# Output products of a gated delta-rule layer: block-diagonal P in one full-array product, or dense P in four row tiles

## The chip, the cores and the metric

The kernel runs on one core of one Trainium2 chip. The metric is the device time of one execution in microseconds (us). Times of parts come from the trace of one profiled execution.

## The reference

One decoder block over 16 sequences of 64 tokens with 256 features: a gated delta-rule attention with 16 key heads and 32 value heads of 128 (two value heads per key head), then a softmax mixing over a context, then a feed-forward part with ternary weights. Only the end of the attention matters here. Cut to it:

```python
def step(state, ts):
    q_t, k_t, v_t, g_t, b_t = ts
    state = state * g_t[..., None, None]
    kv_mem = jnp.einsum('bhk,bhkv->bhv', k_t, state)
    delta = b_t[..., None] * (v_t - kv_mem)
    state = state + jnp.einsum('bhk,bhv->bhkv', k_t, delta)
    o_t = jnp.einsum('bhk,bhkv->bhv', q_t, state)
    return (state, o_t)
_, core = lax.scan(step, state0, (qs, ks_, vs, ge, bs_))
core = core.transpose(1, 0, 2, 3).reshape(bs, s, VAL_DIM)
core = core * lax.rsqrt(jnp.mean(core * core, axis=-1, keepdims=True) + EPS)
core = core * (1.0 + norm_w)
core = core * jax.nn.silu(z)
return jnp.einsum('bsv,hv->bsh', core, W_out)
```

## The kernel before

The scan is not run token by token. Each sequence of 64 tokens is cut into two halves of 32, and within a step all sequences are worked on at once: four sequences by 32 tokens fill the 128 partitions (`QB` = 4 sequences, `QUADS` = 4 such groups). The outer loop goes over the 16 key heads (`NK`), one step `n` per head, with the two value heads of the head as `r` (`REP` = 2). A triangular system per head, sequence and half gives u1 (first half) and u2 (second half); the output is then the product of u with P, the decayed products of queries and keys.

The steps are staged in a software pipeline written out by hand. Each engine has a function `period(n, before, two)` that puts its instructions in a fixed order: the projections, the convolution and the norm of step n, the solve and the output products of step n-1 (`before`), and the output projection of step n-2 (`two`). Semaphores count the finished pieces; a wait stands ahead of the instruction that needs the piece, and everything behind it on that engine waits too.

TensorE's order in a period: `project(n, (2,))`, `values(before, (0, 1))` (transposes, L1072), `project(n, (3,))`, `values(before, (2, 3))`, `project(n, (4,))`, a quarter of `project_out(two)` (L1137), `project(n, (5,))`, another quarter, `sums(n)` (L1029, the squared norms of q and k), `project(n, (6, 7))`, `project_z(before, (0, 1))`, `keys_queries(n)` (L1056 and L1058, 32-column tiles), the rest of `project_out(two)`, `project_z(before, (2, 3))`, and `solve(before)`. `solve` holds u1 (L1084), the lower blocks (L1092), u2 (L1099), with `project` of the next step between them, and at its end the output products: L1113 (u1 with `p1`) and L1117 (u2 with `p2`). All projections run through `exact` (L999).

In the products before, `p1` and `p2` are block-diagonal: four sequences stand in four blocks of 32 rows, and the other entries are zero, set once by GpSimd at L358. One product takes all 128 rows and gives 256 columns (four sequences by 64 tokens) for the first half and 128 for the second. The four banks of `o_bank` hold one value head and half of the sequences each; `s_o` counts them one by one. ScalarE squares each bank (`square_out`, L533), VectorE multiplies it by the norm weight and by silu(z) (`gate_output`, L821), GpSimd adds the squares into `sqsum` (`sum_squares`, L393, two instructions a step). VectorE fills P in `p_blocks` (L792 and L794): 16 instructions a step on 32 partitions each, in part between the two heads' gates. The banks of `o_bank` are shared with `project` units 2 and 3 and with `values`, so these wait for the gates (`s_core`). The banks that `p_blocks` reads are shared with `project` unit 4, which waits for `s_p`.

VectorE's norm of q and k is `normalize` (L760), two instructions a step, behind ScalarE's L500. GpSimd's main work is the substitution in `substitute` (L375 and L377), which starts when `diagonal_blocks` (L769) has gone out to memory and come back as `sub_a`; then come `sum_squares` and `split` (L364). Its result returns by way of memory as `xinv`, which `solve` waits for. SyncE issues these transfers in a fixed order.

After the last step TensorE sums `sqsum` over the partitions (L1194) between two parts of `project_out`, and what follows (the mean square, the residual, the mixing, the feed-forward part) needs that sum.

Of the kernel before, what the change touches and what calls it, by code (L numbers as in the profile page):

```python
# [12 lines left out]
P = 128  # L13
# [12 lines left out]
BANK = 512  # L26
# [37 lines left out]
def program(nc, io):  # L64
    with ExitStack() as ctx:
# [27 lines left out]
        p1 = sb("p1", [P, REP, QUADS, QB * SEQ])  # L93
        p2 = sb("p2", [P, REP, QUADS, P])
# [44 lines left out]
        sb("spare", [P, 2 * TOK])  # L139
        hid_hi, hid_lo = (sb(n, [P, FF // P, TOK], F32R) for n in ("hid_hi", "hid_lo"))  # L140
# [13 lines left out]
        result = p1[:].rearrange("p a b c -> p (a b c)").rearrange("p (t d) -> p t d", d=D)  # L154
# [12 lines left out]
        kq2v = kq2[:, 0:QUADS * 2 * HALF].rearrange("p (g c t) -> p g c t", g=QUADS, c=2)  # L167

# [85 lines left out]
        def _(sp):  # L254
# [30 lines left out]
            def tail_loads():  # L285

                sp.wait_ge(s_p, 16 * NK)
# [67 lines left out]
        def _(pool):  # L355
            nc.gpsimd.memset(xinv[:], 0.0).then_inc(s_xfree, 32)
            for tile in (p1, p2, a21[0], a21[1]):
                nc.gpsimd.memset(tile[:], 0.0).then_inc(s_zero, 1)  # L358
# [41 lines left out]
            pool.wait_ge(s_zero, 5)  # L400
# [5 lines left out]
        def _(act):  # L406
# [109 lines left out]
            def copy_first(n):  # L516
                for r in range(REP):
                    act.wait_ge(s_u1, n.lin(2, r + 1))
                    if n.at_least(1):
                        act.wait_ge(s_o, n.lin(4))  # L520
# [7 lines left out]
            def square_out(n):  # L528
                for u in range(4):
                    act.wait_ge(s_o, n.lin(4, u + 1))  # L530
                    if n.at_least(1):
                        act.wait_ge(s_sqs, n.lin(2, u // 2 - 1))
                    nc.scalar.activation(osq[:, u // 2, (u % 2) * BANK:(u % 2 + 1) * BANK], o_bank[u][:],  # L533
                                         ACT.Square).then_inc(s_osq, 1)

            def copy_values(n, units):
                for u in units:
                    half, r = u // 2, u % 2
                    act.wait_ge(s_vt, n.lin(4, u + 1))
                    if n.at_least(1):  # L540
                        act.wait_ge(s_o, n.lin(4))
# [92 lines left out]
        def _(dve):  # L634
# [150 lines left out]
            def p_blocks(n, r, seqs):  # L785

                dec = decay[:, n.lin(1), r]
                if n.at_least(1):
                    dve.wait_ge(s_o, n.lin(4, 2 * r - 2))
                for b in seqs:  # L790
                    rows = slice(b * HALF, (b + 1) * HALF)
                    nc.vector.tensor_tensor(p1[rows, r, :, b * SEQ:(b + 1) * SEQ], kq1v[rows, :, 0],  # L792
                                            dec[rows, :, 0:2 * HALF], ALU.mult).then_inc(s_p, 1)
                    nc.vector.tensor_tensor(p2[rows, r, :, rows], kq2v[rows, :, 0],  # L794
                                            dec[rows, :, 2 * HALF:], ALU.mult).then_inc(s_p, 1)
# [16 lines left out]
            def gate_output(n, r):  # L812
                norm = w_out[n.slot][:, WO:WO + REP]
                dve.wait_ge(s_nw, n.lin(1, 1))
                if n.at_least(1):
                    dve.wait_ge(s_op, n.lin(4))
                for u in (2 * r, 2 * r + 1):
                    h = u % 2
                    dve.wait_ge(s_osq, n.lin(4, u + 1))
                    dve.wait_ge(s_zs, n.lin(4, u + 1))  # L820
                    nc.vector.scalar_tensor_tensor(  # L821
                        core[:, r, h * BANK:(h + 1) * BANK], o_bank[u][:], norm[:, r:r + 1],
                        z[:, r, h * BANK:(h + 1) * BANK], ALU.mult, ALU.mult).then_inc(s_core, 1)
# [8 lines left out]
            def period(n, before=None, two=None):  # L832
                convolve(n, 1)
                if not n.at_least(1):
                    finish_decays(0)
                    dve.wait_ge(s_zero, 5)
# [14 lines left out]
                if before is None:  # L851
                    for r in range(REP):
# [459 lines left out]
```

## Time and profile before

| what | value |
|---|---|
| median of 3 runs | 907.27 us |
| lowest and highest run | 904.92 and 933.09 us |
| span of the profiled execution, first to last instruction | 933.3 us |
| TensorE busy, its weight loads | 810.4 us (87%), 641.7 us (69%) |
| VectorE, ScalarE, GpSimd busy | 714.1 us (77%), 557.9 us (60%), 529.0 us (57%) |

The profiled execution's own time is that of the slowest run, so its span is longer than the median. Busy time of TensorE counts pipelined matmuls, whose ends are modelled. The head loop takes most of the span, up to about 770 us; the part after the loop takes the rest. In the timeline a row gives the start and the length in us, the engine, the line, the operation, what is written and read, and in square brackets the idle time in front with what ended it; rows that follow each other with one form are merged (x2, x8).

### The profile page before, as it was taken

What the parts mean: (1) busy time and instruction counts of PE and PEld (TensorE: products, weight loads), DVE (VectorE), ACT (ScalarE), POOL (GpSimd) and SP (SyncE); (2) the same over time, 40 slices, a digit from 0 to 9 for tenths busy, and PEclk for the clock granted to TensorE, in tenths of its full rate; (3) what the DMA queues carried; (4) which work ended last, traced back from release to release, by engine and by line L of the source; (5) the groups of instructions that cost most, each with busy time, mean ns of one, the idle gap of its engine ahead of it and who ended that gap; (6) DMA issues with size and microseconds to landing.
All of it is one profiled execution on the core that took longest, in us unless ns stands there. A gap on an engine that the chain in (4) does not pass through costs nothing. (4 is left out here: it accounts for less than half of the span.)

```text
span 933.3 us, 16302 instructions
## 1 busy us (share of the span) xinstructions
PE 810.4 (87%) x4818; PEld 641.7 (69%) x4818; DVE 714.1 (77%) x1254; ACT 557.9 (60%) x967; POOL 529.0 (57%) x1058
## 2 busy tenths in 40 slices
PE   5958788989898989898989898989898999476978
PEld 5535375868686868685868686868686868374558
DVE  4998968777777777777777777777777776758884
ACT  4777648394848574848394848394848384122552
POOL 4515848585858585757484858584858574820000
PEclk9989989999999999999999999999999999887979
DMA  4002041313131313131313131313131212710001
GB/s 131 11 0 58 12 103 29 86 35 81 34 79 34 79 34 79 34 79 34 79 34 79 25 88 34 79 34 79 24 89 34 58 35 64 229 18 0 1 1 46
DMA packets 119810, 50.38 MB, mean 54 GB/s; under 512 B 104672, under 2 KB 109024, under 8 KB 119392
## 3 DMA queue, kind: packets, MB, share of 16 engines
q1 hardware_dynamic: 119776, 49.96, 22.5%
q8 instruction: 17, 0.28, 0.1%
q14 instruction: 17, 0.14, 0.0%
HBM read 40.51 MB, written 9.44 MB: 54 GB/s over the span
## 5 line engine op out<-in xcount | busy, mean ns | idle before, releaser
L375 POOL TENSOR_TENSOR sub_t<-sub_a,sub_x 128x126 f32<-128x126 f32 (+22 forms) x496 | 187.3, 378 | 210.8 <-DMA sub_a<-scr_a 173.2
L752 DVE SCALAR_TENSOR_TENSOR arena<-bank,w_tap,arena 128x504 f32<-128x504 f32 (+2 forms) x384 | 253.9, 724 | 14.6 <-ACT arena L466 13.6
L377 POOL TENSOR_TENSOR sub_x<-sub_x,sub_t 128x126 f32<-128x126 f32 (+22 forms) x496 | 190.9, 385 | 38.9
L999 PE MATMUL bank<-x_hi,w_split 128*128 128x512 f32 x512 | 190.3, 420 | 9.3 <-DVE p L794 5.3
L1137 PE MATMUL bank<-w_out,core 128*128 128x256 f32 x512 | 131.0, 409 | 1.6 <-DVE core L821 1.5
L760 DVE TENSOR_TENSOR arena<-arena 128x1024 f32<-128x1024 f32 x32 | 85.8, 2720 | 54.9 <-ACT arena L500 54.9
L999 PEld LDWEIGHTS bank<-x_hi,w_split 128*128 128x128 f32 x512 | 98.1, 192 | 41.7 <-ACT arena L494 10.8
L1137 PEld LDWEIGHTS bank<-w_out,core 128*128 128x128 f32 x512 | 104.0, 206 | 20.3 <-DVE core L821 1.7
L466 ACT ACTIVATE arena<-bank,w_tap 128x512 f32<-128x512 f32 x128 | 85.7, 685 | 53.5 <-PE bank L999 53.4
L506 ACT ACTIVATE z<-bank 128x512 f32<-128x512 f32 x64 | 36.6, 597 | 109.3 <-PE bank L999 109.1
L999 PE MATMUL bank<-x_lo,w_split 128*128 128x512 f32 x256 | 101.4, 396 | 0.0
L393 POOL TENSOR_TENSOR sqsum<-sqsum,osq 128x1024 f32<-128x1024 f32 x32 | 85.2, 2662 | 14.3 <-ACT osq L533 12.9
L999 PE MATMUL bank<-x_hi,wz_split 128*128 128x512 f32 x256 | 87.2, 402 | 0.7 <-ACT decay L442 0.7
L805 DVE SCALAR_TENSOR_TENSOR vt<-bank,vt 128x512 f32<-128x512 f32 x32 | 22.1, 692 | 82.8 <-PE bank L1092 82.1
L1113 PE MATMUL bank<-p,u 128*128 128x256 f32 x256 | 76.4, 380 | 0.0
L1056 PE MATMUL bank<-arena 128*32 128x128 f32 x512 | 28.7, 308 | 51.2 <-DVE arena L760 50.9
L364 POOL TENSOR_TENSOR w_split<-w_raw,w_split 128x1024 fp32r<-128x1024 f32 x16 | 47.7, 2981 | 35.4 <-ACT w_split L453 26.7
L533 ACT ACTIVATE osq<-bank 128x512 f32<-128x512 f32 x64 | 38.2, 598 | 45.8 <-PE bank L1117 45.8
L1029 PE MATMUL bank<-arena,consts 128*128 128x512 f32 x128 | 58.3, 595 | 4.5 <-ACT arena L488 4.5
L792 DVE TENSOR_TENSOR p<-bank,decay 32x256 f32<-32x256 f32 x128 | 53.7, 419 | 3.5
L999 PEld LDWEIGHTS bank<-x_hi,wz_split 128*128 128x128 f32 x256 | 48.1, 188 | 11.6 <-ACT decay L442 1.5
L1056 PEld LDWEIGHTS bank<-arena 128*32 128x32 f32 x512 | 14.3, 115 | 60.3 <-DVE arena L760 49.2
(147 smaller groups left out, 1590.4 us busy)
## 6 DMA issues: line engine op xcount, KB each, us to landing
w_raw<-in_w_qkv SPq DMA_DIRECT2D x16, 512.0 KB, 4.8
sub_a<-scr_a SPq DMA_DIRECT2D x32, 256.0 KB, 3.7
w_out<-in_w_out SPq DMA_DIRECT2D x16, 257.0 KB, 4.2
wz_raw<-in_w_z SPq DMA_DIRECT2D x16, 256.0 KB, 3.6
sub_x<-in_eye SPq DMA_DIRECT2D x16, 256.0 KB, 2.8
scr_a<-a_diag SPq DMA_DIRECT2D x16, 256.0 KB, 3.4
scr_x<-sub_x SPq DMA_DIRECT2D x32, 128.0 KB, 2.8
xinv<-scr_x SPq DMA_DIRECT2D x64, 64.0 KB, 2.2
```

The lines of the kernel that those rows point to most:

```text
L364: nc.gpsimd.tensor_tensor(w_split[:, 1], w_raw[:], w_split[:, 0], ALU.subtract).then_inc(s_wlo, 1)
L375: nc.gpsimd.tensor_tensor(sub_t[:, 0:c, 0:r], a_col, x_row, ALU.mult).then_inc(s_sub, 1)
L377: nc.gpsimd.tensor_tensor(sub_x[:, 0:c, s + 1:], sub_x[:, 0:c, s + 1:], sub_t[:, 0:c, 0:r], ALU.subtract).then_inc(s_sub, 1)
L393: nc.gpsimd.tensor_tensor(sqsum[:], sqsum[:], osq[:, r], ALU.add).then_inc(s_sqs, 1)
L466: nc.scalar.activation(conv_dst[blk][:, h * BANK:(h + 1) * BANK], conv_bank[u][:], ACT.Copy, scale=w_tap[n.slot][:, blk * TAPS + 3:blk * T ...
L752: ins = nc.vector.scalar_tensor_tensor(out, pre, w_tap[n.slot][:, blk * TAPS + tap:blk * TAPS + tap + 1], out, ALU.mult, ALU.add)
L760: nc.vector.tensor_tensor(qk[part], qk[part], rn[part], ALU.mult).then_inc(s_qkn, 1)
L792: nc.vector.tensor_tensor(p1[rows, r, :, b * SEQ:(b + 1) * SEQ], kq1v[rows, :, 0], dec[rows, :, 0:2 * HALF], ALU.mult).then_inc(s_p, 1)
L999: ins = mm(out, split[:, a, col(kc)], x[:, kc, x_cols], start=(k == 0), stop=(k == len(terms) - 1))
L1029: mm(pj[u][:], ones, rn[:, u // TH, (u % TH) * BANK:(u % TH + 1) * BANK], start=True, stop=True).then_inc(s_ss, 1)
L1113: ins = mm(out, u1[:, r, q], p1[:, r, q], start=True, stop=False)
L1137: ins = mm(bank[:, g * D:(g + 1) * D], core[:, r, t * P:(t + 1) * P], w_out[n.slot][:, r * D:(r + 1) * D], start=(r == 0), stop=(r == REP ...
```

## The change

Three things are done.

- The output products run in four row tiles. P is dense: `p1` is 128 x (2, 4, 64) and `p2` is 128 x (2, 4, 32), and each sequence's 32 rows are one tile with its own product and its own bank: `o_bank` now holds one sequence of each group per bank. There are 64 products of 32 rows in place of 16 of 128 rows. They start when both copies of u2 are there, and `s_o` is raised once, behind the last product.
- VectorE fills P in two instructions on 128 partitions. All gates come ahead of them. `square_out`, `gate_output` and `sum_squares` go by sequence instead of by head, and both instructions of `sum_squares` wait for all four squares.
- The norm weight is multiplied into the output weights in `right_side` (two instructions more), so the gate is a product of two tensors.

`result` gets room of its own, and two memsets of GpSimd are left out.

```diff
-        p1 = sb("p1", [P, REP, QUADS, QB * SEQ])
-        p2 = sb("p2", [P, REP, QUADS, P])
+        p1 = sb("p1", [P, REP, QUADS, SEQ])
+        p2 = sb("p2", [P, REP, QUADS, HALF])
...
+        result = sb("result", [P, TILES, D])
...
+        def by_seq(ap):
+            return ap.rearrange("p c (g b t) -> p b c g t", g=QUADS, b=QB)
+
+        osqv = osq[:].rearrange("p c t -> p (c t)").rearrange("p (b c u) -> p b c u", b=QB, c=REP)
...
-                sp.wait_ge(s_p, 16 * NK)
+                sp.wait_ge(s_p, 2 * NK)
...
-            for tile in (p1, p2, a21[0], a21[1]):
+            for tile in (a21[0], a21[1]):
...
                 for r in range(REP):
-                    pool.wait_ge(s_osq, n.lin(4, 2 * r + 2))
+                    pool.wait_ge(s_osq, n.lin(4, 4))
                     if r or n.at_least(1):
                         pool.wait_ge(s_sqs, n.lin(2, r))
-                    nc.gpsimd.tensor_tensor(sqsum[:], sqsum[:], osq[:, r], ALU.add).then_inc(s_sqs, 1)
+                    total = sqsum[:].rearrange("p (g b t) -> p b g t", g=QUADS, b=QB)
+                    nc.gpsimd.tensor_tensor(total, total, osqv[:, :, r].rearrange("p b (g t) -> p b g t", t=SEQ),
+                                            ALU.add).then_inc(s_sqs, 1)
...
             def square_out(n):
-                for u in range(4):
-                    act.wait_ge(s_o, n.lin(4, u + 1))
-                    if n.at_least(1):
-                        act.wait_ge(s_sqs, n.lin(2, u // 2 - 1))
-                    nc.scalar.activation(osq[:, u // 2, (u % 2) * BANK:(u % 2 + 1) * BANK], o_bank[u][:],
+                act.wait_ge(s_o, n.lin(1, 1))
+                if n.at_least(1):
+                    act.wait_ge(s_sqs, n.lin(2))
+                for b in range(QB):
+                    nc.scalar.activation(osqv[:, b].rearrange("p c u -> p (c u)"), o_bank[b][:],
                                          ACT.Square).then_inc(s_osq, 1)
...
-            def p_blocks(n, r, seqs):
+            def p_blocks(n):
...
+                nc.vector.tensor_tensor(p1[:], kq1v[:, :, 0].unsqueeze(1).broadcast_to([P, REP, QUADS, SEQ]),
+                                        dec[:, :, :, 0:2 * HALF], ALU.mult).then_inc(s_p, 1)
+                nc.vector.tensor_tensor(p2[:], kq2v[:, :, 0].unsqueeze(1).broadcast_to([P, REP, QUADS, HALF]),
+                                        dec[:, :, :, 2 * HALF:], ALU.mult).then_inc(s_p, 1)
...
             def right_side(n):
...
+                dve.wait_ge(s_nw, n.lin(3, 1))
+                for r in range(REP):
+                    part = w_out[n.slot][:, r * D:(r + 1) * D]
+                    nc.vector.tensor_scalar(part, part, norm[:, r:r + 1], None, ALU.mult).then_inc(s_nw, 1)
...
+                dve.wait_ge(s_zs, n.lin(4, 4))
+                for b in range(QB):
+                    dve.wait_ge(s_osq, n.lin(4, b + 1))
+                    nc.vector.tensor_tensor(by_seq(core[:])[:, b], o_bank[b][:].rearrange("p (c g t) -> p c g t", c=REP, g=QUADS),
+                                            by_seq(z[:])[:, b], ALU.mult).then_inc(s_core, 1)
...
                 if before is not None:
-                    gate_output(before, 0)
-                    p_blocks(n, 0, (0, 1, 2))
-                    gate_output(before, 1)
-                    p_blocks(n, 0, (3,))
-                    p_blocks(n, 1, range(QB))
+                    gate_output(before)
+                p_blocks(n)
...
+                pe.wait_ge(s_p, n.lin(2, 2))
+                pe.wait_ge(s_zs, n.lin(4, 2))
+                pe.wait_ge(s_r2, n.lin(2, 2))
+                pe.wait_ge(s_u2c, n.lin(2, 2))
+                out = [bank[:].rearrange("p (c g t) -> p c g t", c=REP, g=QUADS) for bank in o_bank]
+                blocks = [(r, q, b) for r in range(REP) for q in range(QUADS) for b in range(QB)]
+                for r, q, b in blocks:
+                    rows = slice(b * HALF, (b + 1) * HALF)
+                    ins = mm(out[b][:, r, q], u1[rows, r, q], p1[rows, r, q], start=(r == q == 0), stop=False,
+                             tile_position=(b * HALF, 0), skip_group_check=True)
...
+                for r, q, b in blocks:
+                    rows = slice(b * HALF, (b + 1) * HALF)
+                    ins = mm(out[b][:, r, q, HALF:], u2[rows, r, q], p2[rows, r, q], start=False,
+                             stop=(r == REP - 1 and q == QUADS - 1), tile_position=(b * HALF, 0), skip_group_check=True)
+                ins.then_inc(s_o, 1)
...
             def project_out(n, units=range(4), final=False):
 
+                pe.wait_ge(s_nw, n.lin(3, 3))
```

## Rows read from the trace of the kernel before

**Rows 1.** Waits of the whole span: who waited for whom, us, times, longest

```profile
DVE vt L805 <- PE bank L1092: 82.1, 26, 7.2
PE bank L1056 <- DVE arena L760: 50.9, 24, 6.5
```

**Rows 2.** Timeline of VectorE at L760, some steps: start, length, idle before

```profile
94.05 2.58 DVE L760 TENSOR_TENSOR arena<-arena 128x1024 f32<-128x1024 f32 x2 [4.00 <-ACT arena L500]
...
155.46 6.46 DVE L760 TENSOR_TENSOR arena<-arena 128x1024 f32<-128x1024 f32 x2 [2.81 <-ACT arena L500]
...
531.85 4.55 DVE L760 TENSOR_TENSOR arena<-arena 128x1024 f32<-128x1024 f32 x2 [3.70 <-ACT arena L500]
...
576.25 6.01 DVE L760 TENSOR_TENSOR arena<-arena 128x1024 f32<-128x1024 f32 x2 [3.69 <-ACT arena L500]
...
623.80 6.75 DVE L760 TENSOR_TENSOR arena<-arena 128x1024 f32<-128x1024 f32 x2 [3.71 <-ACT arena L500]
```

**Rows 3.** Timeline of GpSimd at L393 in three of these steps

```profile
529.57 5.75 POOL L393 TENSOR_TENSOR sqsum<-sqsum,osq 128x1024 f32<-128x1024 f32 x2
...
575.47 5.71 POOL L393 TENSOR_TENSOR sqsum<-sqsum,osq 128x1024 f32<-128x1024 f32 x2
...
621.31 4.87 POOL L393 TENSOR_TENSOR sqsum<-sqsum,osq 128x1024 f32<-128x1024 f32 x2
```

**Rows 4.** Stretches: length, busy PE, PEld, DVE, ACT, POOL, clock, DMA share, GB/s

```profile
536.40:576.20 39.80, 39.19 (x234) 32.41 (x235) 30.22 (x58) 25.88 (x47) 25.70 (x64) 1.00 0.20 53
582.30:623.80 41.50, 41.01 (x234) 33.72 (x235) 30.25 (x58) 24.45 (x43) 27.39 (x65) 0.96 0.22 55
```

**Rows 5.** Timeline of TensorE from the output products to unit 4

```profile
459.29 0.60 PE L1113 MATMUL bank<-p,u 128*128 128x256 f32 x2
...
464.31 0.38 PE L1117 MATMUL bank<-p,vt 128*128 128x128 f32 x2
464.45 0.48 PE L999 MATMUL bank<-x_hi,w_split 128*128 128x512 f32 x1
...
467.23 0.48 PE L999 MATMUL bank<-x_hi,w_split 128*128 128x512 f32 x1
...
468.69 1.03 PE L1072 MATMUL bank<-consts,arena 128*128 128x128 f32 x8
470.11 0.50 PE L999 MATMUL bank<-x_hi,w_split 128*128 128x512 f32 x1 [0.38 <-DVE p L794]
```

**Rows 6.** Timeline of ScalarE: the second copy of u2, the fourth square

```profile
459.49 0.59 ACT L526 COPY vt<-bank 128x512 f32<-128x512 f32 x1 [0.31 <-PE bank L1099]
...
464.73 0.60 ACT L533 ACTIVATE osq<-bank 128x512 f32<-128x512 f32 x1 [0.64 <-PE bank L1117]
```

**Rows 7.** Groups by line and form: count, busy us, mean ns, idle before

```profile
L792 DVE TENSOR_TENSOR p<-bank,decay 32x256 f32<-32x256 f32 x128 | 53.7, 419 | 3.5
L830 DVE TENSOR_TENSOR attn<-bank,attn 128x512 f32<-128x512 f32 x64 | 41.4, 683 | 9.4 <-PE bank L1137 8.9
L794 DVE TENSOR_TENSOR p<-bank,decay 32x128 f32<-32x128 f32 x128 | 35.4, 277 | 0.0
L398 POOL TENSOR_TENSOR core<-osq,consts 128x512 f32<-128x512 f32 x4 | 5.9, 1507 | 7.6 <-DVE osq L683 7.6
```

**Rows 8.** Timeline of TensorE: first half of the key-query products, column tiles

```profile
439.12 0.45 PE L1056 MATMUL bank<-arena 128*32 128x128 f32 x8 [1.87 <-DVE arena L760]
...
439.70 0.34 PE L1058 MATMUL bank<-arena 128*32 128x64 f32 x8
```

**Rows 9.** Timeline behind the last solve: products, GpSimd's last addition, its sum

```profile
828.00 0.60 PE L1113 MATMUL bank<-p,u 128*128 128x256 f32 x2
...
834.12 2.35 POOL L393 TENSOR_TENSOR sqsum<-sqsum,osq 128x1024 f32<-128x1024 f32 x1 [0.26 <-ACT osq L533]
...
836.71 1.84 PE L1194 MATMUL bank<-consts,sqsum 128*128 128x1 f32 x16
```

**Rows 10.** Timeline of TensorE: start of the first solve

```profile
119.95 3.78 PE L1084 MATMUL bank<-vt,xinv 128*128 128x128 f32 x16 [6.25 <-DMA xinv<-scr_x]
```

More of the change, by code:

```diff
@@ L519, in copy_first @@
                     if n.at_least(1):
-                        act.wait_ge(s_o, n.lin(4))
+                        act.wait_ge(s_o, n.lin(1))
                     nc.scalar.copy(u1[:, r].rearrange("p q d -> p (q d)"), sv[r][:]).then_inc(s_u1c, 1)
@@ L783, in lower_blocks @@
                         dec[rows, :, :, HALF:2 * HALF], ALU.mult).then_inc(s_a21, 1)
-            def p_blocks(n, r, seqs):
-                dec = decay[:, n.lin(1), r]
+            def p_blocks(n):
+                dec = decay[:, n.lin(1)]
                 if n.at_least(1):
[L789 to L795, printed above, removed]
+                    dve.wait_ge(s_o, n.lin(1))
+                nc.vector.tensor_tensor(p1[:], kq1v[:, :, 0].unsqueeze(1).broadcast_to([P, REP, QUADS, SEQ]),
+                                        dec[:, :, :, 0:2 * HALF], ALU.mult).then_inc(s_p, 1)
+                nc.vector.tensor_tensor(p2[:], kq2v[:, :, 0].unsqueeze(1).broadcast_to([P, REP, QUADS, HALF]),
+                                        dec[:, :, :, 2 * HALF:], ALU.mult).then_inc(s_p, 1)
             def right_side(n):
@@ L835, in period @@
                     finish_decays(0)
-                    dve.wait_ge(s_zero, 5)
+                    dve.wait_ge(s_zero, 3)
                 convolve(n, 2)
@@ L850, in period @@
                     right_side(before)
-                if before is None:
-                    for r in range(REP):
-                        p_blocks(n, r, range(QB))
                 split_z(n)
@@ L874, in _ @@
             ternary(1)
-            for r in range(REP):
-                gate_output(Step(NK - 1), r)
+            gate_output(Step(NK - 1))
             add_out(Step(NK - 1), (0, 1), last_bank)
@@ L1011, in project @@
                         if n.at_least(1):
-                            pe.wait_ge(s_p, n.lin(16))
+                            pe.wait_ge(s_p, n.lin(2))
                     elif n.at_least(2):
@@ L1101, in solve @@
                     ins.then_inc(s_u2, 1)
-                for u in range(4):
-                    r, h = u // 2, u % 2
-                    pe.wait_ge(s_p, n.lin(16, 8 * r + 8))
-                    if u < 2:
-                        pe.wait_ge(s_zs, n.lin(4, u + 1))
-                    else:
-                        pe.wait_ge(s_u2c, n.lin(2, u - 1))
-                    for g in range(2):
-                        q = 2 * h + g
-                        out = o_bank[u][:, g * QT:(g + 1) * QT]
-                        ins = mm(out, u1[:, r, q], p1[:, r, q], start=True, stop=False)
-                        if u == 0 and g == 0:
-                            ins.then_inc(s_xfree, 32)
-                        pe.wait_ge(s_u2c, n.lin(2, r + 1))
-                        ins = mm(out.rearrange("p (b t) -> p b t", t=SEQ)[:, :, HALF:], u2[:, r, q],
-                                 p2[:, r, q].rearrange("p (b t) -> p b t", t=HALF), start=False, stop=True)
-                    ins.then_inc(s_o, 1)
+                pe.wait_ge(s_p, n.lin(2, 2))
[8 more added lines that the diff above has]
+                             tile_position=(b * HALF, 0), skip_group_check=True)
+                    if (r, q, b) == (0, 0, 0):
+                        ins.then_inc(s_xfree, 32)
+                for r, q, b in blocks:
[3 more added lines that the diff above has]
+                ins.then_inc(s_o, 1)
             def project_out(n, units=range(4), final=False):
+                pe.wait_ge(s_nw, n.lin(3, 3))
                 for u in units:
@@ L1186, in _ @@
             pe.wait_ge(s_wts, 2)
-            pe.wait_ge(s_p, 16 * NK)
+            pe.wait_ge(s_p, 2 * NK)
             mm(kq1[:, 0:2], ones, wsum[:, 0:2], start=True, stop=True).then_inc(s_wtq, 2)
```

18 lines of the change are left out of this document (4 added, 14 removed).

## The prediction

> **What bounds the kernel now.** I read the waits first, then the timeline of one step of the head loop, then the stretches with their clock. TensorE works almost without a gap from one step to the next, except in one place: `keys_queries` (L1056) waits for the norm of q and k on VectorE (L760), 50.9 us in all [rows 1]. The reader should see that this norm, two instructions (halves) of 128x1024, takes 2.58 us where GpSimd runs only small instructions (step 1), but 4.55, 6.01 and 6.75 us in later steps [rows 2]. There GpSimd runs the two additions of `sum_squares` (L393) at the same time [rows 3]. Norm and addition take turns: a half of the norm that meets an addition runs only behind it.
>
> Two lengths make a step. From the end of one norm (531.85 + 4.55 = 536.40) to the start of the next (576.25) it is 39.85 us; from 582.26 to 623.80 it is 41.54. The second stretch has a granted clock of 0.96 against 1.00 [rows 4]: TensorE stood idle longer in front of it, and some of it ran at 1.2 GHz instead of 2.4; this costs 1.7 us. `sum_squares` starts 39.07 us after the norm's end (536.40 to 575.47), and 39.05 (582.26 to 621.31): its chain (GpSimd's substitution behind two DMAs) hangs on the norm before, not on TensorE's products. So the next norm begins 0.8 us after `sum_squares` without the drop and 2.3 to 2.7 us after with it, and its length follows from that: 2.28 us (531.85 less 529.57) gives 4.55, since one half slips in between the two additions; 2.49 us (623.80 less 621.31) gives 6.75, since both halves wait. The edge lies at about 2.4, one addition. Of the norms of steps 2 to 15 five are long (first and last: 155.46 and 623.80), four near 5.9, five near 4.5; the ten steps from 155.46 to 623.80 take 46.83 us each [rows 2]. A step is thus 39.85 + norm + perhaps 1.7, and a change on TensorE's line counts twice: directly, and by where it puts the norm against `sum_squares`.
>
> **The change on TensorE's line.** The products of a step run from 459.29 to the last pass at 464.31 + 0.38 = 464.69; the next projection, `project(n, (2,))`, starts at 464.45 with no wait, and `project(n, (4,))` at 470.11 after 0.38 us for `p_blocks` [rows 5]. From there on nothing changes, so I ask when `project(n, (4,))` starts.
>
> Start: all products now wait for both copies of u2; the second ends at 459.49 + 0.59 = 460.08 [rows 6], so they begin near 460.14 (0.05 for a handoff: the square at 464.73 follows 464.69 by 0.04). That is 0.85 us of new idle time.
>
> Length X: 64 products of 32 rows, each two passes (fp32 products stand as two in the trace), are 128 weight loads of 128 columns and 128 short streams. No row shows row tiles. One load: 16 loads with streams of one column take 1.84 us [rows 9], (1.84 - 0.25) / 15 = 0.11 each; a full-array pass that loads 128 and streams 128 columns also takes (1.03 - 0.27) / 7 = 0.11 (468.69, [rows 5]), so load and stream overlap. Streams: 64 columns 0.055, 32 columns 0.027. Below: the loads cost nothing, and four tiles stream at once, 16 x 0.055 + 16 x 0.027 = 1.3 us. Above: loads go one by one, 128 x 0.11 = 14.1. Nearest row: `keys_queries` in four column tiles puts 32 passes between 439.12 and 440.04 [rows 8]; one by one they would need 16 x 0.11 + 16 x 0.055 = 2.6 us, less the last one's 0.2 of drain it took 0.7. Four tiles do run abreast, in loads and streams. I take that: 32 loads per tile x 0.11 = 3.5, and X = 3.5; last end 460.14 + 3.5 + 0.2 = 463.86.
>
> The Trainium skill (TensorE: Matmul & The Clock Gate, Part 3, "What overlaps and what doesn't") says that a load overlaps matmuls in flight only where the row groups differ. The full-array rows above show overlap on the same rows, against it; by the rule load and stream in one tile would take turns and X would be 3.5 + 1.3 = 4.8.
>
> Behind it: squares and gates ran under the products; now all come after the single `s_o`. Square 0.60 from 463.90, gate as a TENSOR_TENSOR of 128x512 from PSUM 0.68 [rows 7] to 465.22, and `project(n, (2,))` starts at 465.27, 0.82 later than before. It takes 1.46 (467.23 to 468.69), to 466.73; the later gates end 0.6 to 0.7 apart, the fourth by 467.26, so `values` waits about 0.1; 8 passes x 0.11, the second projection at 467.7, then 1.46 and again 8 passes: `project(n, (4,))` at 470.0. `p_blocks` is gone from this line: 8 x 0.419 + 8 x 0.277 = 5.6 us become two instructions, about 0.68 and 0.41 by rows of like size, done at 468.4. So 470.0 against 470.11: the shift is -0.1 us, with X at 3.5; in general X - 3.65.
>
> Free edits: the two TENSOR_SCALARs of 128x256 in `right_side`, under 0.68 us each, lie in VectorE's wait for L1092, 82.1 us over 32 instructions [rows 1]; without that cover they would cost up to 1.4 us a step. The memsets left out stand on GpSimd before anything waits. In step 0 `p_blocks` ends 4 us earlier, but `solve(0)` waits 6.25 us for xinv [rows 10], so nothing comes of it. `project_out`'s wait for the scaled weights is one step old when it is read. SyncE's new count of `s_p` has the same meaning.
>
> Tail: the last `sum_squares` began under the products and ended at 834.12 + 2.35 = 836.47, just ahead of L1194 [rows 9]. Now both additions follow the fourth square. The last products start at 828.0; by the working above (0.85, X, drain, four squares) the fourth square ends 7.0 us later, at 835.0, two additions end near 839.8, and L1194, which the rest of the kernel waits for, comes 3.1 us late.
>
> **Sum.** Direct: 14 steps (`solve` 0 to 13) x -0.1 = -1.5. Norm: starts 2.3 to 2.7 us after `sum_squares` move 0.1 earlier, across the edge for perhaps two of the five long ones, 2.2 us each: -4. Tail +3. Together -2.5 on the profiled 933.3. That execution is the slowest of the three runs, 26 us over the median of 907.27; I scale: 930.8 / 933.3 x 907.27 = 905.
>
> **Rivals.**
> 1. Slower: loads of row tiles go one by one, X = 14.1, shift +10.4. The norm then misses `sum_squares` altogether: 39.85 + 10.4 + 2.58 = 52.8 a step, 6.0 x 14 + 3 = +87, 992 us. Against it are the column tiles; for it, that each load brings 128 columns and not 32. The shorter norm absorbs much: 39.85 + 2.58 leaves 4.4 us free, so it costs over 2% only from a shift of about 5.5, X = 9.2.
> 2. Load and stream take turns (the rule above): X = 4.8, shift +1.15. After a drop the norm starts 3.6 after `sum_squares`, waits 1.3 for its end, and takes 3.6 in place of 6.75: 41.54 + 1.15 + 3.6 = 46.3, -0.5 x 14 + 3 = -4, 903 us. The same holds if TensorE's clock falls behind the products (1.7 a step).
> 3. Faster: X of 2 or less, shift -1.65. After a drop the norm starts 0.8 behind (6.0), else ahead of `sum_squares` (one half waits, 4.55): (41.54 - 1.65 + 6.0 + 39.85 - 1.65 + 4.55) / 2 = 44.3, -35 + 3, 876 us. The 0.11 of a load speaks against it.
> 4. `sum_squares` slows, since it now writes `sqsum` in pieces of 64: between 2.35 us [rows 9] and, by L398's 1507 ns for 512 elements with broadcast inputs [rows 7], 3.0. I take 2.4, as the simple form is the same instruction. At 3.0 both halves wait 0.6 longer, 1.0 to 1.2 a step: +16 + 4, about 926 us.
>
> **Chances.** Forecast 0.46, rival 2 0.20, rival 1 0.14, rival 3 0.06, rival 4 0.14. Forecast and rival 2 may still land in other norms: all long and all with drops would be (6.75 + 1.7 - 46.83 + 39.85) x 14 = +21, with the tail 931 us scaled; all short without drops would save far more than 2%. So they give 0.08 faster, 0.54 same, 0.04 slower; rival 4 0.08 same, 0.06 slower. Faster 0.14, same 0.62, slower 0.24, at 2%, about what a measurement of this kernel can tell from no change. The range, 885 to 931, leaves out rivals 1 and 3; the forecast alone has 889 to 925.
>
> **What would show it.** Row-tiled products taking about 3.7 us from first to last; a TensorE wait of about 1.4 us before `project(n, (2,))`; no wait for `p_blocks` before `project(n, (4,))`; norm plus `sum_squares` still colliding, a step within 46 to 47.5; L1194 about 3 us later against the last `solve`. Products of over 9 us, or additions near 3 us, would make it wrong; so would a norm that stays clear of `sum_squares` in most steps.

## The result and the profile after

| what | before | after |
|---|---|---|
| median | 907.27 us (three runs), 918.33 us (with a fourth, 929.38) | 938.84 us |
| lowest and highest run | 904.92 and 933.09 us | 936.55 and 944.17 us |
| profiled span | 933.3 us | 937.2 us |
| granted clock, 140 to 785 us | 0.98 | 0.93 |

The changed kernel takes 1.037 times as long as the kernel before (95% interval 1.029 to 1.045), above the range of 885 to 931. The ratio takes the executions of before near 905 us and leaves out those near 930; the profile ahead of the prediction is of one of the latter, and why there are two kinds is the first finding below.

Against that profile the change looks almost harmless: 937.2 against 933.3 us of span. One step of TensorE after (it answers to [rows 5]):

```profile
456.34 2.01 PE L1113 MATMUL bank<-p,u 32*128 32x64 f32 x64 [0.77 <-ACT vt L535]
458.15 1.97 PE L1119 MATMUL bank<-p,vt 32*128 32x32 f32 x64
461.63 0.80 PE L1001 MATMUL bank<-x_hi,w_split 128*128 128x512 f32 x1 [1.51 <-DVE core L831]
...
464.35 1.91 PE L1074 MATMUL bank<-consts,arena 128*128 128x128 f32 x8
...
468.62 0.47 PE L1001 MATMUL bank<-x_hi,w_split 128*128 128x512 f32 x1
```

The products take 456.34 to 460.12, 3.8 us, and `project(n, (2,))` waits 1.5 us, as forecast. But the first pass of that projection takes 0.80 us, not 0.48, and unit 4 starts at 468.62, 12.3 us behind the first product. The stretches of the same step (length, busy PE, PEld, DVE, ACT, POOL, clock, DMA share, GB/s) show why, and the last row is the whole loop:

```profile
456.40:460.10 3.70, 3.70 (x128) 3.60 (x128) 1.44 (x3) 0.00 (x0) 3.09 (x8) 0.99 0.00 0
460.20:466.80 6.60, 5.17 (x16) 4.39 (x17) 3.41 (x6) 3.15 (x7) 5.58 (x14) 0.50 0.00 0
140.00:785.00 645.00, 592.41 (x5139) 491.60 (x5137) 426.38 (x670) 419.27 (x711) 425.35 (x907) 0.93 0.25 56
```

From the products' end on, TensorE runs at 1.2 GHz for 6.6 us. In some steps the clock falls while the products still run, and then they take up to 5.1 us. This is such a step, the products and then the stretch of their second part:

```profile
410.10 2.01 PE L1113 MATMUL bank<-p,u 32*128 32x64 f32 x64 [0.77 <-ACT vt L535]
411.91 3.32 PE L1119 MATMUL bank<-p,vt 32*128 32x32 f32 x64
```

```profile
412.40:415.20 2.80, 2.80 (x55) 2.69 (x52) 0.00 (x0) 0.00 (x0) 2.37 (x6) 0.50 0.00 0
```

VectorE's norms and GpSimd's additions after, in the steps that answer to [rows 2] and [rows 3]:

```profile
158.91 4.65 DVE L770 TENSOR_TENSOR arena<-arena 128x1024 f32<-128x1024 f32 x2 [3.70 <-ACT arena L509]
...
390.05 3.79 DVE L770 TENSOR_TENSOR arena<-arena 128x1024 f32<-128x1024 f32 x2 [3.70 <-ACT arena L509]
...
437.69 2.37 DVE L770 TENSOR_TENSOR arena<-arena 128x1024 f32<-128x1024 f32 x2 [3.71 <-ACT arena L509]
...
759.82 4.54 DVE L770 TENSOR_TENSOR arena<-arena 128x1024 f32<-128x1024 f32 x2 [3.70 <-ACT arena L509]
```

```profile
386.70 4.92 POOL L401 TENSOR_TENSOR sqsum<-sqsum,osq 128x1024 f32<-128x1024 f32 x2
...
432.92 4.92 POOL L401 TENSOR_TENSOR sqsum<-sqsum,osq 128x1024 f32<-128x1024 f32 x2
```

Every norm from step 2 on still starts behind `sum_squares` (here 3.35 and 4.8 us), but so far behind that it collides less: 3.87 us a norm over steps 2 to 14 against 5.77 before. Steps 2 to 15 take (759.82 - 158.91) / 13 = 46.22 us; before, (763.51 - 155.46) / 13 = 46.77. So the loop lost nothing against the profiled execution; the start lost 3.5 us (158.91 against 155.46), and the part from the norm of step 15 on lost 7.6 (937.2 - 759.82 against 933.3 - 763.51). The groups by form and the waits after:

```profile
L401 POOL TENSOR_TENSOR sqsum<-sqsum,osq 128x1024 f32<-128x1024 f32 x32 | 80.4, 2513 | 20.0 <-ACT osq L543 18.5
L831 DVE TENSOR_TENSOR core<-bank,z 128x512 f32<-128x512 f32 x64 | 39.7, 682 | 56.3 <-ACT osq L543 56.3
```

```profile
PE bank L1058 <- DVE arena L770: 26.9, 19, 6.5
PE bank L1001 <- DVE core L831: 20.6, 14, 1.5
PE bank L1113 <- ACT vt L535: 12.3, 16, 0.8
```

### The profile page after: what moved, and what is told of

Its sections match the earlier page's. It is cut to its first block and busy times, and to the rows that moved or that the text cites. A ratio compares the mean times of both kernels' runs of the same rounds, so it can differ in the third digit from the quotient of the medians.

```text
span 937.2 us, 18873 instructions
## 1 busy us (share of the span) xinstructions
PE 812.3 (87%) x6354; PEld 651.6 (70%) x6354; DVE 630.7 (67%) x1062; ACT 551.6 (59%) x967; POOL 519.5 (55%) x1056
## 5 line engine op out<-in xcount | busy, mean ns | idle before, releaser
L382 POOL TENSOR_TENSOR sub_t<-sub_a,sub_x 128x126 f32<-128x126 f32 (+22 forms) x496 | 182.1, 367 | 197.8 <-DMA sub_a<-scr_a 160.3
L1001 PE MATMUL bank<-x_hi,w_split 128*128 128x512 f32 x512 | 206.1, 452 | 25.1 <-DVE core L831 20.6
L384 POOL TENSOR_TENSOR sub_x<-sub_x,sub_t 128x126 f32<-128x126 f32 (+22 forms) x496 | 196.6, 396 | 38.9
L1001 PEld LDWEIGHTS bank<-x_hi,w_split 128*128 128x128 f32 x512 | 107.8, 211 | 58.9 <-DVE core L831 22.3
L1001 PE MATMUL bank<-x_lo,w_split 128*128 128x512 f32 x256 | 109.6, 428 | 0.0
L770 DVE TENSOR_TENSOR arena<-arena 128x1024 f32<-128x1024 f32 x32 | 61.2, 1952 | 56.1 <-ACT arena L509 56.1
L401 POOL TENSOR_TENSOR sqsum<-sqsum,osq 128x1024 f32<-128x1024 f32 x32 | 80.4, 2513 | 20.0 <-ACT osq L543 18.5
L831 DVE TENSOR_TENSOR core<-bank,z 128x512 f32<-128x512 f32 x64 | 39.7, 682 | 56.3 <-ACT osq L543 56.3
L552 ACT COPY vt<-bank 128x512 f32<-128x512 f32 x64 | 35.4, 589 | 49.8 <-PE bank L1074 49.8
L1001 PEld LDWEIGHTS bank<-x_lo,w_split 128*128 128x128 f32 x256 | 54.2, 212 | 7.9
L839 DVE TENSOR_TENSOR attn<-bank,attn 128x512 f32<-128x512 f32 x64 | 41.4, 683 | 19.2 <-PE bank L1140 18.7
```

What stands on the lines that cost most here:

```text
L382: nc.gpsimd.tensor_tensor(sub_t[:, 0:c, 0:r], a_col, x_row, ALU.mult).then_inc(s_sub, 1)
L384: nc.gpsimd.tensor_tensor(sub_x[:, 0:c, s + 1:], sub_x[:, 0:c, s + 1:], sub_t[:, 0:c, 0:r], ALU.subtract).then_inc(s_sub, 1)
L401: nc.gpsimd.tensor_tensor(total, total, osqv[:, :, r].rearrange("p b (g t) -> p b g t", t=SEQ), ALU.add).then_inc(s_sqs, 1)
L770: nc.vector.tensor_tensor(qk[part], qk[part], rn[part], ALU.mult).then_inc(s_qkn, 1)
L831: nc.vector.tensor_tensor(by_seq(core[:])[:, b], o_bank[b][:].rearrange("p (c g t) -> p c g t", c=REP, g=QUADS), by_seq(z[:])[:, b], ALU.m ...
L839: nc.vector.tensor_tensor(out, bank[u][:], out, ALU.add).then_inc(s_opa, 1)
```

## Experiments

All times are medians; steps, clocks and rows are of each run's own trace.

**1. The kernel before, again (unchanged).**

> The kernel before, unchanged: its three times stood at 905, 907 and 933 us, and the only trace is of the 933. Both theories below need a trace of the shorter execution. If the 28 us lie in TensorE's clock, a trace near 905 us shows a granted clock of 0.98 or more, no half-clock stretch behind the norm (L760) in steps 3 to 14, norms of 4.5 to 4.6 us and steps of 44.4 us (the length that the undropped steps of the 933 us trace have); 13 steps x 2.4 = 31 less. If the 28 us lie elsewhere (a slower chip, the start or the tail), the steps stay near 46.8 us and the half-clock stretches are there again.

Measured: 906.21 to 935.9 us in four executions; the trace has a span of 905.0. The norm and GpSimd's next addition in one step:

```profile
465.10 2.43 DVE L760 TENSOR_TENSOR arena<-arena 128x1024 f32<-128x1024 f32 x2 [3.69 <-ACT arena L500]
```

```profile
468.91 4.85 POOL L393 TENSOR_TENSOR sqsum<-sqsum,osq 128x1024 f32<-128x1024 f32 x2
```

The order is turned round: the norm runs ahead of `sum_squares`, free of it, in steps 2 to 13, and steps take about 44 us (44.63 over all, as the last two steps fall back; in step 14 the norm starts at 687.53, the addition at 687.48). So the 28 us between executions go with an order. Neither theory of my expectation had named it: the norms take 2.4 us, not 4.5. The clock follows the order: in the 933 us trace nine half-clock stretches of 3.4 us stand behind norms, while here the loop has two. In these two traces the orders part in step 2: there the norm starts 0.3 us behind the addition in the 933 us trace (155.46 and 155.15) and 1.3 us ahead of it in this one (155.50 and 156.82). In the changed kernel it starts 2.2 us behind (158.91 and 156.74).

These two traces are the two ends: of 65 executions of this kernel on record beside the runs, 20 lie below 908 us, 24 above 930 and 21 between. Those between may lose the short order earlier in the loop than this one did; none of them was traced.

**2. What lowers the clock.** Edits of the changed kernel: full-array products in place of the two loops over row tiles, with every wait kept (each sequence then gets the sum over four, so this kernel does not give the layer's output); and dense matmuls that nobody reads, three behind the products, or these and two in front.

```diff
-                for r, q, b in blocks:
...
+                        ins = mm(dst, u1[:, r, q], p1[:, r, q].unsqueeze(1).broadcast_to([P, QB, SEQ]), start=True, stop=False)
+                        ins = mm(dst[:, :, HALF:], u2[:, r, q], p2[:, r, q].unsqueeze(1).broadcast_to([P, QB, HALF]),
+                                 start=False, stop=True)
```

```diff
+                        ins = mm(kq2[:, 2 * P:], ident, consts[:, 0:2 * P], start=True, stop=True)
...
                 ins.then_inc(s_o, 1)
+                fill(3).then_inc(s_fill, 1)
```

> After the change, with the products as eight pairs of full-array matmuls of 128 rows as the kernel before had them (the values are wrong: each sequence gets the sum over four). All waits, the dense P, the single s_o, squares and gates stay as in the changed kernel, so the idle times before and behind the products stay, and only the row tiles go. Theory A (the sparse row-tiled stream lets TensorE's clock fall behind the products): no half-clock stretch starts at the products' end, granted clock 0.96 or more; the products take 5.4 instead of 3.8 us, a step 39.85 + 1.55 + 4.5 = 45.9 us, 920 to 932 us in all. Theory B (the idle times of 0.85 us before and 1.5 us behind the products let it fall): the half-clock stretches of 6.8 us stay behind the products, granted clock about 0.91, and the longer products come on top, 14 x 1.6 = 22 us less what the norm absorbs: 945 to 960 us.

> After the change, with three full-array matmuls of 128x256 that nobody reads (written to the unused half of the second key-query bank) behind the products, 6 passes x 0.22 = 1.3 us in TensorE's 1.5 us wait for the first gate; the 0.85 us before the products stay idle. Theory A (the sparse products themselves): the half-clock stretches stay, behind the products or a little later, 930 to 945 us. Theory B (the idle time): most or all half-clock stretches behind the products go, each step loses about 2.6 us of half-clock time (6.8 us of stretch less 1.5 of idle, halved), part of it taken back by the norm: 900 to 915 us.

> As the run with three full-array matmuls behind the products, and two more (0.87 us) in the 0.85 us in front of them, so that TensorE has no idle time from the solve to the next projection. Theory A: the half-clock stretches stay, 930 to 945 us. Theory B: none stays behind the products, granted clock 0.97 or more, 895 to 910 us.

Measured: 940.63, 945.11 and 961.02 us. The times settle nothing: the first lies between the two ranges expected, the second just above that of theory A, the third above both. The granted clock in the traces does. With full-array products the same waits stand around them, and no half-clock stretch follows in any of 14 steps; this run's timeline of TensorE and the stretch behind the products:

```profile
456.67 0.67 PE L1116 MATMUL bank<-p,u 128*128 128x256 f32 x2 [0.77 <-ACT vt L535]
...
463.64 0.50 PE L1001 MATMUL bank<-x_hi,w_split 128*128 128x512 f32 x1 [1.49 <-DVE core L831]
...
468.19 0.48 PE L1001 MATMUL bank<-x_hi,w_split 128*128 128x512 f32 x1
```

```profile
462.20:469.00 6.80, 5.36 (x32) 4.60 (x33) 4.83 (x9) 5.13 (x10) 5.76 (x14) 1.00 0.00 0
```

With both fills there is no idle time, and the clock still falls right behind the row tiles (timeline, then stretches):

```profile
471.82 1.03 PE L1110 MATMUL bank<-consts 128*128 128x256 f32 x4
472.78 2.01 PE L1122 MATMUL bank<-p,u 32*128 32x64 f32 x64
474.62 2.04 PE L1128 MATMUL bank<-p,vt 32*128 32x32 f32 x64
476.59 2.93 PE L1110 MATMUL bank<-consts 128*128 128x256 f32 x6
```

```profile
472.80:476.30 3.50, 3.50 (x129) 3.50 (x128) 1.46 (x3) 0.00 (x0) 2.95 (x8) 1.00 0.00 0
476.40:479.60 3.20, 3.20 (x15) 2.60 (x12) 2.18 (x4) 2.06 (x4) 2.68 (x7) 0.50 0.02 5
```

Counting stretches that begin during the products or within 2.5 us of their end, there are 14 in 14 steps of the changed kernel, most of 6.8 us, 10 with the fill behind, 10 with both fills, most of 3.4, and none with full-array products. So it is the row-tiled stream that takes the clock down, and with the idle time it does so more often and for longer. Whether that is the 32 rows, the short streams or the number of instructions was not separated.

But the loss is not the clock alone: without these stretches, at a clock of 0.98 over the loop as in the profile before, the time stayed at 940.63, in the longer order (norm of step 2 at 159.34, steps of 46.08). The longer products are in that time too, so it is no price of the clock; experiment 4 has one. The times of the fills say little, as TensorE stalled behind them for no cause that the profile shows (24.2 us in five waits with both fills).

**3. The order held fast.** One wait on GpSimd, in every step but the last, or in step 1 alone:

```diff
                 if before is not None:
+                    if not n.last():
+                        pool.wait_ge(s_qkn, n.lin(2, 4))
                     sum_squares(before)
```

> The kernel before with one wait more on GpSimd: the two additions of sum_squares of step n start only when the norm of step n + 2 is done (the norm that runs beside them), in every step but the last. Theory R (the order of norm and sum_squares decides): the repeated kernel before ran 905 us with the norm ahead of sum_squares (norm 2.43 us, steps of 43.1 to 45.3) and 933 us with it behind (norm up to 6.75, steps 46.8), so with the order fixed no execution is near 930: 895 to 908 us in every round, no half-clock stretch behind the norm. Theory K (the order only follows from a slower clock or chip): executions near 930 us remain, and the added wait costs up to 13 x 3 us where sum_squares is made late.

> The changed kernel with the same one wait more on GpSimd (sum_squares behind the norm that runs beside it). In the trace of the changed kernel every norm from step 2 on starts 2.2 to 4.8 us behind sum_squares, as in the 933 us trace of before. Theory R (the change is slower because its steps always fall into that order): norms of 2.4 us, TensorE without a wait for them, steps of 44 to 44.6 us in place of 46.2, 13 x 1.7 = 22 to 29 less: 908 to 918 us. Theory C (the half-clock stretches behind the row-tiled products cost it, whatever the order): they stay, about 2.6 us each, on a TensorE line that the norm no longer waits on: steps of 46 us or more, 930 to 945 us.

> The changed kernel with that wait in step 1 alone: only the sum_squares of step 0 is held back until the norm of step 2 is done; it runs once. If the order, once taken, keeps itself (Theory R: in the 905 us trace sum_squares delays GpSimd's next part and so the next sum_squares by as much), the norms of steps 2 to about 12 run ahead of sum_squares and the time is within 10 us of the run with the wait in every step. If each step finds its order anew (Theory C, or the changed kernel's own lengths), step 3 or 4 is back at norms of 3.5 us and more behind sum_squares: 930 to 940 us.

Measured: the kernel before 903.72 us, all ten runs between 895 and 908, none near 930; the changed kernel 916.73 (914 to 920); with the wait once 936.33. The order alone is worth 22 us to the changed kernel. The rest, 13 us, is its own: TensorE waits for no norm any more and is slow on its own line, 44.6 us in most steps, with the half-clock stretch at the products in 14 of 14.

GpSimd shows that the wait does different things in the two. In the kernel before no addition waits for the norm in the traced execution: it keeps the order by itself. In the changed kernel all 14 do, 3.3 to 7.2 us each, 77.8 us in all:

```profile
430.16 4.84 POOL L403 TENSOR_TENSOR sqsum<-sqsum,osq 128x1024 f32<-128x1024 f32 x2 [5.59 <-DVE arena L772]
```

What keeps the order in the kernel before stands, as the rows have it, in SyncE's queue. This is the kernel before with the wait; its norm ended at 422.65 and a_diag was ready at 425.9:

```profile
423.76 1.27 SPq L326 DMA_DIRECT2D scr_x<-sub_x  x2
427.33 1.93 SPq L331 DMA_DIRECT2D xinv<-scr_x  x4
...
430.27 0.38 SPq L302 DMA_DIRECT2D scr_a<-a_diag  x1
...
433.88 1.13 SPq L309 DMA_DIRECT2D sub_a<-scr_a  x2
```

The substitution of the step before ends just behind the norm, so its result goes out first and the store of a_diag waits 4.4 us. The next substitution, and the next `sum_squares`, come that much later: about 45 us behind the norm instead of 39. With the single wait in the changed kernel the substitution had ended 5 us ahead of the norm's end, the store (165.67) found the queue empty, and the order was lost in the next step (the addition at 202.12, the norm at 204.57). My expectation that the order would keep itself was wrong, by these rows for that reason. So the late norm of step 2 does not by itself give the changed kernel the longer order: put right there, the order was lost a step later, and with the wait in every step the additions stand ready more than 5 us too early in most steps, long after the start.

**4. What is left is the clock.** Full-array products as in 2 and the wait as in 3.

> The run with full-array products in place of the row-tiled ones (the values are wrong: each sequence gets the sum over four), and with sum_squares behind the norm as in the two runs that fixed the order. With the order fixed the changed kernel took 916.7 us and the kernel before 903.7; in the former TensorE waits for no norm and no xinv, and its step is 44.57 us, of which 6.8 us lie at half clock behind the products (1.5 of them idle, so 2.65 us lost). Theory C2 (in this order the half clock is what is left of the loss): without it the line is 44.57 - 2.65 + 1.6 (longer products) = 43.5 us, under the 44.1 of the kernel before in this order: 902 to 910 us. If the waits of 0.85 and 1.5 us alone make the rest, the longer products come on top: 920 to 935 us.

Measured: 905.42 us, steps of 43.80, full clock from 140 to 740 us. The waits of 0.77 and 1.5 us are those of the 916.73 us run and the products are longer; the clock makes up for that and for 11 us more. (As in 2, each sequence gets the sum over four.)

**5. The waits taken away.** Two buffers of P, made early; the key-query banks take the place of the sv banks; `values` moves ahead of `project(n, (2,))`.

```diff
-        o_bank = [pj[2], pj[3], *sv]
+        o_bank = [pj[2], pj[3], kq1, kq2]
...
                 lower_blocks(n)
+                p_blocks(n)
...
                     if (r, q, b) == (0, 0, 0):
                         ins.then_inc(s_xfree, 32)
+                pe.wait_ge(s_u2c, n.lin(2, 2))
```

> The changed kernel with sum_squares behind the norm, and with the waits around the products taken away by buffers: P has two buffers and is made right after lower_blocks, so the key-query banks are free before the products and take the place of the sv banks; the first half of the products then waits for no copy of u2, and the transposes of values (8 passes, 0.9 us) move into the wait for the first gate. Theory R with a full clock: TensorE saves the 0.85 us in front, 0.9 of the 1.5 behind, and the products are 3.8 in place of 5.2 as before: about 1.3 us a step less than the kernel before in its shorter order, 885 to 898 us. Theory C: the row-tiled stream still brings half-clock stretches of 6.8 us, 2.6 to 3.4 a step: 915 to 930 us.

> The kernel with two buffers of P, without the wait that puts sum_squares behind the norm. In the run with it, the additions began 2.8 to 6.2 us after the norm's start and the norm takes 2.5, so the wait was never what held them. If the length of TensorE's line decides the order (the changed kernel's 42.2 us from norm to norm is too long, this one's 39.2 to 40.8 in steps without a wait is not), it takes the shorter order by itself: 904 to 910 us in all rounds, norms of 2.5 us. If the order needs the wait: executions of 920 us and more.

> The kernel with two buffers of P once more, for one look beside the others of this chip: 904 to 910 us, TensorE waiting about 40 us in all for xinv.

Measured: 906.09 us with the wait of 3, 908.02 without it (905 to 910 in ten runs), 908.79 for the former once more (SyncE still stores a_diag in it, whatever its label says). The order needs no wait here: without it the norms take 2.4 to 2.6 us in every step, and the norm of step 2 starts at 153 us. That came as expected if the length of TensorE's line decides the order. The first time lies between the two ranges expected (885 to 898 and 915 to 930): nothing is gained on the kernel before in that order, and TensorE waits 47.5 us in all for xinv: the loop of substitution and SyncE's queue, 44.1 us a step, is the bound.

**6. That loop made shorter.** The store of a_diag goes from SyncE's queue to ScalarE's, sub_a is loaded ahead of wz_raw; all with the wait of 3.

```diff
                 silu(n, 5)
+                act.wait_ge(s_ad, n.lin(2, 2))
+                if n.at_least(1):
+                    act.wait_ge(s_ain, n.lin(48))
+                nc.scalar.dma_start(scr_a.rearrange("g b s t -> (b s) g t"),
+                                    a_diag[:].rearrange("p h r q t -> p (h r q) t")).then_inc(s_aout, 16)
```

> The kernel before with sum_squares behind the norm, and with the store of a_diag taken from SyncE's queue to ScalarE's (issued after the silu of units 4 and 5), the load of sub_a ahead of that of wz_raw. In the fixed order the kernel before has steps of 44.1 us, and two lines run close together: GpSimd's substitution (29.1 us) plus 14.9 us from its end to the next one's start, in which SyncE's queue sends scr_x, xinv and sub_x before it stores a_diag (6.5 us after the substitution's end, though a_diag is done 1 us after it); and TensorE, which waits 1.5 to 2 us a step for xinv. Theory L (that loop is the bound in this order): sub_a comes 3.5 to 4 us earlier, TensorE's own 39.85 + 2.45 = 42.3 us become the step, 13 x 1.8 = 23 us less: 876 to 888 us. If TensorE's line is the bound already: 898 to 908 us.

> The changed kernel with sum_squares behind the norm and the store of a_diag on ScalarE's queue, as the kernel before ran it in 876.5 us. With the order fixed alone the changed kernel took 916.7 us and TensorE waited for neither norm nor xinv: its line of 44.57 us was the step already. So the earlier store should give it nothing: 910 to 918 us, steps of 44.6, and the change costs 34 to 42 us in this frame (per step: 0.77 and 1.5 idle, 2.65 of half clock, less 1.6 of shorter products and 0.4 of the wait for p_blocks = 2.9; 14 x 2.9 = 41). If part of its loss was still the loop of GpSimd: under 905 us.

> The kernel with two buffers of P (row tiles without the waits around them), sum_squares behind the norm, and now the store of a_diag on ScalarE's queue (the run labelled e11 did not have that). Without the loop of GpSimd its step is TensorE's line: the shortest fixed parts of the run with SyncE's store were 38.9 to 39.3 us, plus 2.45 for the norm: 41.3 to 41.8 against 42.40 of the kernel before in this frame, 8 to 14 us less in 13 steps, 862 to 870 us with the clock as it was in those steps. If TensorE, now without waits for xinv, still falls to half clock for 3.4 us in each step, 1.7 a step come on top: 875 to 890 us.

> The kernel before in the frame of 876.5 us (sum_squares behind the norm, the store of a_diag on ScalarE's queue), with the norm weight alone moved as the change does it: two TENSOR_SCALARs scale w_out in VectorE's wait, and the gates are TENSOR_TENSORs without it. I costed this at nothing: 874 to 879 us. If the two instructions (0.62 us for both) stand in the way of the right sides, up to 14 x 0.6 = 8 more: 882 to 886.

| in this frame | median us | step us | clock in the loop |
|---|---|---|---|
| kernel before | 876.50 | 42.40 | 1.00 |
| norm weight alone moved | 875.04 | 42.26 | 1.00 |
| changed kernel | 916.94 | 44.82 | 0.92 |
| two buffers of P | 869.31 | 41.80 | 0.99 |

In the first three TensorE's line is now the step, so the change shows its whole price: 40 us. In the last TensorE still waits for xinv, 20.5 us in eight waits against 14.0 in two in the first. With the waits around the products gone the change is a gain of 6 to 7 us (866.87 to 872.57 us against 872.91 to 878.28 in the two kernels with full-array products), the fastest kernel here. It takes 0.962 (0.957 to 0.966) of the kernel before without this frame, and the frame alone gives 0.968. No run has two buffers of P with full-array products, so how much of the gain is the row tiles' own is not shown. Its products, without the wait in front and with 0.50 us of the one behind:

```profile
420.08 1.95 PE L1104 MATMUL bank<-vt,xinv 128*128 128x128 f32 x16
421.96 2.01 PE L1116 MATMUL bank<-p,u 32*128 32x64 f32 x64
423.80 1.94 PE L1123 MATMUL bank<-p,vt 32*128 32x32 f32 x64
425.66 1.09 PE L1077 MATMUL bank<-consts,arena 128*128 128x128 f32 x8
427.25 0.50 PE L1004 MATMUL bank<-x_hi,w_split 128*128 128x512 f32 x1 [0.50 <-DVE core L834]
```

Here a half-clock stretch follows the products in 3 of 14 steps, of 3.4 us each, and in 7, 5 and 5 of 14 in the three traces of 5. Row tiles with both waits around them lost the clock in every step, without them only in some; what decides in the single step stays open.

## Why the prediction was wrong

**The scaling, the step that failed first.** "I scale: 930.8 / 933.3 x 907.27 = 905" took the 26 us between the executions as a factor that the changed kernel would share. They go with two orders of norm and `sum_squares`; the profile showed one, and the repeated run showed the other at the time of the two shorter runs. Left unscaled, the 930.8 would have been 8 us short of the 938.97 profiled. The changed kernel takes the order of the profile, by its times in every run: with the wait of experiment 3 its additions stand ready 3.3 to 7.2 us before the norm is done, in every step. That order costs it 938.84 - 916.73 = 22 of the 34 us by which it missed the forecast.

**The shift of unit 4, -0.1 us.** At full clock the rule was right: from the first product to unit 4 the forecast is 470.0 - 460.14 = 9.86 us with X = 3.5, so 11.56 with the X of 5.2 of full-array products, and the run with them has 468.19 - 456.67 = 11.52. With row tiles it is 468.62 - 456.34 = 12.28. The missing 2.4 us are the half clock: 6.8 us less 1.5 idle, halved, is 2.65, in this step. I had it as one sentence of rival 2 ("The same holds if TensorE's clock falls behind the products (1.7 a step)"), too small and with the loss absorbed. Absorbed it was, in the profile's order: norms 1.9 us shorter, steps 46.22 where rival 2 had 46.3. In the other order nothing absorbs it: 916.73 against 905.42, 11 us.

**What held.** X: 3.8 us with the drain where 3.7 was forecast, in the steps in which the clock holds until the end; that fits loads in four tiles abreast. The Trainium skill (TensorE: Matmul & The Clock Gate, Part 3, "What overlaps and what doesn't") lets a load overlap matmuls in flight only in other row groups; by that X would be 4.8. The rows are against it. The wait in front, 0.77 where 0.85 was forecast; the wait behind, 1.5 for 1.4; the gate, 682 ns for 683; `sum_squares`, 2513 ns a piece where 2.4 and at most 3.0 was forecast, so rival 4 did not come. The norm weight is free (875.04 against 876.50). The signs that I had named came: products, waits, a step of 46.22 us, a sum 3 to 4 us late. None of them looked at the clock, at the start or at the other order.

**The tail, +3.1 us.** From the first product to L1197 it is 837.87 - 826.08 = 11.8 us against 8.7 in [rows 9], 3.1 more, and the 0.77 in front comes on top: 3.9 where 3.1 was forecast for both. And the sum and the rest of `project_out` run at half clock, 3.58 us in place of 1.84 and 7.63 in place of 5.43. After, then before:

```profile
826.08 2.01 PE L1113 MATMUL bank<-p,u 32*128 32x64 f32 x64 [0.77 <-ACT vt L535]
...
834.19 3.75 PE L1140 MATMUL bank<-w_out,core 128*128 128x256 f32 x8 [3.40 <-DVE core L831]
837.87 3.58 PE L1197 MATMUL bank<-consts,sqsum 128*128 128x1 f32 x16
841.31 7.63 PE L1140 MATMUL bank<-w_out,core 128*128 128x256 f32 x24
```

```profile
834.88 1.99 PE L1137 MATMUL bank<-w_out,core 128*128 128x256 f32 x8 [1.47 <-DVE core L821]
...
838.41 5.43 PE L1137 MATMUL bank<-w_out,core 128*128 128x256 f32 x24
```

This half clock does not need the row tiles: with full-array products and the same wait of 3.40 us for the gates it is there as well.

```profile
833.52 2.58 PE L1140 MATMUL bank<-w_out,core 128*128 128x256 f32 x8 [3.40 <-DVE core L831]
837.19 3.57 PE L1197 MATMUL bank<-consts,sqsum 128*128 128x1 f32 x16 [1.09 <-POOL sqsum L401]
840.63 7.56 PE L1140 MATMUL bank<-w_out,core 128*128 128x256 f32 x24
```

**The start.** "Nothing comes of it" held for the direct cost and missed a shift. The first solve waits for xinv until 122.12, 2.2 us later than in [rows 10]: the substitution of step 0 takes 35.3 us, 33.7 before. The rows point to VectorE's work beside it: GpSimd's two instructions of 128x108 take 0.39 us each in the profile before and 0.79 and 0.72 after, where VectorE's products for the decay (L715) run from 101.06 on, before from 102.87. No run tried it alone. With 1.3 us of TensorE's line it makes the norm of step 2 3.5 us later.

**Rival 1** (loads one by one) and **rival 3** (X of 2 or less) fell with X.

## What to carry to other kernels

Where runs of one kernel fall into two groups, find what differs between them before scaling a profile: two engines that meet once a step can have two orders, and a change that makes one engine's line longer can leave only the slower of them, as here, while the shorter line of experiment 5 took the other without help. Price a change in both. And a product made smaller is not yet time saved: see what its last piece now makes wait, and at what clock the work behind it runs.

## What was not expected of the hardware

TensorE's granted clock fell to 0.50 behind 3.50 us of row-tiled products that the profile shows without a gap (with both fills, in 10 of 14 steps), in some steps of the changed kernel even while they ran, and in the loop it stayed at 1.00 behind full-array products with the same 0.77 and 1.5 us of idle time. The Trainium skill (TensorE: Matmul & The Clock Gate, Part 1, "What's actually happening") says that the clock follows how busy the engine has been lately; the trace shows the fall behind a stream without a gap.

One half of the norm takes 1.2 us by itself and 3.4 us beside an addition of GpSimd, and the two kinds of execution come from that. The Trainium skill (SBUF — State Buffer, "Who interferes with whom") says that a VectorE instruction with two SBUF inputs contends with a GpSimd instruction that reads SBUF, and that the one issued first holds the ports; the rows agree.
